# Reordered q, k, v, key rows split between two engines, a deferred mask transfer and moved filler matmuls in a macaron transformer block

## The edit

- ScalarE takes `silus(2)`, `silus(3)` and `magnitudes_h` ahead of `copy_down`.
- q, k and v of the first pair are multiplied ahead of h's transposes of tiles 2 and 3; ScalarE's copies of those, and `downs(3)`, stand later.
- ScalarE writes one copy of the key rows and GpSimd (POOL) the other two; only `scores` waits for these.
- The transfer of the mask rows (1,024 KB written) waits for x and the attention weights. The maxima over the gate and up weights are taken in two pieces, the first after the first transfer.
- `scale` and `rec` of the down weights stand ahead of `add` and `take` of the others.
- Fillers: 16 more between the two products of the fold; 6 become 4 ahead of x's first transposes, 16 become 11 ahead of h's, 16 become 13 ahead of attention's first transposes.

```diff
-WARM_X = [6, 0, 0, 0, 0, 0, 3, 10]
-WARM_H = [16, 0, 0, 0, 0, 0, 4, 8]
+WARM_X = [4, 0, 0, 0, 0, 0, 3, 10]
+WARM_H = [11, 0, 0, 0, 0, 0, 4, 8]
 def chain_of(n):
...
         s_x, s_wgu, s_wdn, s_wa, s_out = sem("x_loaded"), sem("w_gate_up_loaded"), sem("w_down_loaded"), sem("attn_weights_loaded"), sem("stored")
+        s_wgr = sem("w_gate_up_rest_loaded")
         s_guard = sem("least_magnitudes_set")
         s_zero, s_ident, s_const, s_pads = sem("consts_zeroed"), sem("identity_ready"), sem("consts_ready"), sem("w_pads_zeroed")
         s_mrow, s_qmask = sem("mask_row_ready"), sem("q_mask_loaded")
...
         s_qp, s_q1, s_qr, s_q2, s_q3 = sem("q_psum"), sem("q_part1"), sem("q_rest_ready"), sem("q_part2"), sem("q_part3")
         s_v, s_k1, s_kr, s_k2, s_k3 = sem("v_ready"), sem("k_part1"), sem("k_rest_ready"), sem("k_part2"), sem("k_part3")
         s_kTp, s_k = sem("kT_psum"), sem("k_rows_ready")
+        s_kd = sem("diagonal_key_rows_ready")
         s_plp, s_pl = sem("q_rows_psum"), sem("q_rows_ready")
         s_sm, s_smr, s_n1, s_n2 = sem("maximum_psum_written"), sem("maximum_psum_read"), sem("nmax_part1"), sem("nmax_part2")
         s_nl = [sem(f"nmax_rows_loaded{qt}") for qt in range(QT)]
...
         def _(sp):
             whole = GU_TILES * P
             sp.dma_start(W[:, 0:whole].rearrange("p (t k) -> p t k", k=C), w_gate_up[0:whole, :].rearrange("(t p) k -> p t k", p=P)).then_inc(s_wgu, 16)
-            sp.dma_start(W[0:2 * I - whole, whole:whole + C], w_gate_up[whole:2 * I, :]).then_inc(s_wgu, 16)
+            sp.dma_start(W[0:2 * I - whole, whole:whole + C], w_gate_up[whole:2 * I, :]).then_inc(s_wgr, 16)
             sp.dma_start(W[:, 2 * IPAD:2 * IPAD + I], w_down).then_inc(s_wdn, 16)
             for to, of in ((wcd[:, :], wc_down), (wqkv[:, 0:HEADS * HD], wq_up), (wqkv[:, HEADS * HD:], wkv_up), (wproj[:, :], wc_proj)):
                 sp.dma_start(to, of).then_inc(s_wa, 16)
             sp.wait_ge(s_mrow, 1)
+            sp.wait_ge(s_wa, 16 * 4)
+            sp.wait_ge(s_x, 16)
             sp.dma_start(Q[0:MASKROWS, :, :], mask_row[:, :].unsqueeze(1).to_broadcast([MASKROWS, HEADS, T])).then_inc(s_qmask, 16)
             def load_maxima(i, qt):
...
             diagonal = later[:, P:PAIR]
             nc.gpsimd.affine_select(out=diagonal, in_=diagonal, compare_op=ALU.is_ge, fill=NEG, base=0,
                                     pattern=[[-1, P]], channel_multiplier=1).then_inc(s_const, 1)
-            for g in range(1, len(LN_GROUPS)):
+
+            def diagonal_keys(p):
+                pool.wait_ge(s_rstd, 3)
+                pool.wait_ge(s_k, p + 1)
+                keys = K[TERM0:MAX0, :, p * PAIR:(p + 1) * PAIR]
+                nc.gpsimd.tensor_copy(keys[:, 1:3, :], keys[:, 0, :].unsqueeze(1).to_broadcast([MAX0 - TERM0, 2, PAIR])).then_inc(s_kd, 1)
+                pool.wait_ge(s_kd, p + 1)
+
+            roots(1)
+            roots(2)
+            diagonal_keys(0)
+            diagonal_keys(1)
+            for g in range(3, len(LN_GROUPS)):
                 roots(g)
         @block.scalar
...
                 act.wait_ge(s_kTp, p + 1)
                 if p == 0:
                     act.wait_ge(s_pads, 1)
-                terms = kT_ps(p)[TERM0:MAX0, :].unsqueeze(1).to_broadcast([MAX0 - TERM0, 3, PAIR])
-                nc.scalar.copy(K[TERM0:MAX0, :, p * PAIR:(p + 1) * PAIR], terms).then_inc(s_k, 1)
+                nc.scalar.copy(K[TERM0:MAX0, 0, p * PAIR:(p + 1) * PAIR], kT_ps(p)[TERM0:MAX0, :]).then_inc(s_k, 1)
             def exps(u, some=range(HG)):
                 if u >= PR_SLOTS and some[0] == 0:
...
             silus(1)
             copy_xT(2)
             copy_xT(3)
-            copy_down()
             silus(2)
+            silus(3)
             magnitudes_h(0)
             magnitudes_h(1)
-            silus(3)
+            copy_down()
             copy_hT(0)
             copy_hT(1)
             magnitudes_h(2)
             magnitudes_h(3)
             nc.scalar.activation(spare[:, :], half[:, 0:1], ACT.Exp)
             attn_xT(0)
-            copy_hT(2)
             q_part1(0)
-            copy_hT(3)
             q_part1(1)
             q_part2(0)
+            copy_hT(2)
             q_part2(1)
+            copy_hT(3)
             k_rows(0)
             for c in range(5):
                 q_rows(c)
...
             dve.wait_ge(s_pads, 1)
             dve.wait_ge(s_guard, 1)
-            dve.wait_ge(s_wgu, 32)
-            quantize_w("amax", 0)
+            dve.wait_ge(s_wgu, 16)
+            whole = GU_TILES * P
+            nc.vector.tensor_reduce(w_amax[:, 0:whole // BLK], blk(W[:, 0:whole]), AX.X, ALU.max, apply_absolute_value=True)
+            dve.wait_ge(s_wgr, 16)
+            nc.vector.tensor_reduce(w_amax[:, whole // BLK:2 * IPAD // BLK], blk(W[:, whole:2 * IPAD]), AX.X, ALU.max,
+                                    apply_absolute_value=True).then_inc(s_ws["amax"], 1)
             dve.wait_ge(s_x, 16)
             statistics(0)
             moments(0)
...
             shifts(0)
             dve.wait_ge(s_wdn, 16)
             quantize_w("amax", 1)
+            quantize_w("scale", 1)
+            quantize_w("rec", 1)
             quantize_w("add", 0)
-            quantize_w("scale", 1)
             quantize_w("take", 0)
-            quantize_w("rec", 1)
             quantize_x("amax", 0)
             quantize_w("back", 0)
             quantize_x("amax", 1)
...
                     elif at in ST_WIDE:
                         pe.wait_ge(s_attn, 2)
                     elif at == 0:
-                        pe.wait_ge(s_k, UNITS)
+                        pe.wait_ge(s_kd, UNITS)
                         pe.wait_ge(s_v, UNITS)
                     bank = PS[:, st_bank(at), :].rearrange("p (h q) -> p h q", h=HPG)
                     queries = Q[0:KALL, hg * HPG:(hg + 1) * HPG, qt * P:(qt + 1) * P]
...
             def fold():
                 pe.wait_ge(s_wa, 16 * 4)
                 nc.tensor.transpose(PS[0:LAT, 4, 0:C], wcd[:, :], ident[:, :]).then_inc(s_fold, 1)
+                keep_warm(0, 16)
                 pe.wait_ge(s_folded, 1)
                 nc.tensor.matmul(PS[:, 5, 0:NAT], wcdT[:, :], wqkv[:, :], start=True, stop=True).then_inc(s_fold, 1)
...
             h_transposed(1)
             downs(0)
             downs(1)
-            keep_warm(0, 16)
+            keep_warm(0, 13)
             attn_x_transposed(0)
+            queries_keys_values(0)
             h_transposed(2)
             h_transposed(3)
-            queries_keys_values(0)
             downs(2)
-            downs(3)
             pe.wait_ge(s_const, 1)
             k_transposed(0)
-            for c in range(4):
-                place(c)
+            place(0)
+            place(1)
+            downs(3)
+            place(2)
+            place(3)
             keep_warm(5, 2)
             streams(0)
             place(4)
```

## The program it belongs to

```python
def fp4_quant_dequant(x):              # blocks of 16 along the last dim
    scale = max(abs(xb).max(-1) / 6.0, 1e-12)
    return GRID[searchsorted(MID, abs(xb / scale))] * sign(xb) * scale
def ffn(x):                            # H = 128, I = 352
    h = silu(fp4_linear(x, w_gate)) * fp4_linear(x, w_up)
    return fp4_linear(h, w_down)
def attn(x):                           # one k and one v head, shared by 16 query heads
    latent = x @ Wc_down
    q, (k, v) = latent @ Wq_up, split(latent @ Wkv_up)
    return softmax(causal(q @ k.T / sqrt(8))) @ v @ Wc_proj
x = x + 0.5 * ffn(layernorm(x))
x = x + attn(layernorm(x))
x = x + 0.5 * ffn(layernorm(x))
```

## Where the time went without the edit

| what | value |
|---|---|
| time, median of 3 runs | 121.61 us (121.31 to 121.81) |
| the profiled execution: time, span of its slowest core | 121.95 us, 120.1 us (core 7) |
| spans of all cores | 117.5 to 120.1 us |
| mean granted clock, by core | 0.985 on cores 0, 2, 6; 0.971 on the others |
| busy: PE, DVE, ACT, POOL | 79%, 74%, 51%, 12% |
| chain that ended last | PE 53%, DVE 15%, issue 13%, ACT 8%, DMA 6% |

### Profiler output for the unedited kernel

The page is one execution under the profiler, slowest core; times in us unless marked ns, Lnnn a source line. Parts: engine busy times, 40 slices in busy tenths (PEclk is TensorE's granted clock), DMA queues, the critical chain, the costliest instruction groups (busy, mean ns, idle before and its releaser), DMA issues.

```text
span 120.1 us, 2348 instructions; the slowest of 8 cores (117.5 to 120.1 us)
## 1 busy us (share of the span) xinstructions
PE 95.1 (79%) x597; PEld 51.3 (43%) x597; DVE 89.4 (74%) x256; ACT 61.3 (51%) x129; POOL 13.9 (12%) x29
## 2 busy tenths in 40 slices
PE   0295199887998769977589999897898987988792
PEld 0031144553573655755256536333334314644451
DVE  4049897794998376989886897797867787686960
ACT  3100723526172658597396914576787774522330
POOL 6605950000002002000000000010200020100000
PEclk9999855999999999999999999999999999999999
DMA  1899200000000000000000000000000000010001
GB/s 23 212 198 180 49 0 3 0 0 0 0 3 0 5 0 3 0 5 1 3 1 5 0 0 3 0 8 0 6 0 0 0 5 0 0 31 15 0 9 35
DMA packets 3739, 2.41 MB, mean 20 GB/s; under 512 B 656, under 2 KB 3728, under 8 KB 3728
## 3 DMA queue, kind: packets, MB, share of 16 engines
q1 hardware_dynamic: 3200, 2.02, 8.5%
q10 hardware_dynamic: 528, 0.26, 0.9%
HBM read 0.94 MB, written 0.26 MB: 10 GB/s over the span
## 4 chain that ended last, share of the span: by engine, by line
PE 53%; DVE 15%; issue 13%; ACT 8%; DMA 6%; SPq 1%; POOL 1%; DVEq 1%; ACTq 0%; POOLq 0%
PE PS L939 9%; PE PS L1089 7%; DMA w_raw<-w_gate_up 5%; PE PS L962 5%; DVE nmax L721 4%; PE PS L1073 4%; PE PS L963 4%; PE PS L1077 3%; PE PS L1049 3%; PE PS L1010 2%; PE PS L978 2%; ACT PR L439 2%; PE PS L1111 1%; PE PS L1102 1%; PE PS L1047 1%
## 5 line engine op out<-in xcount | busy, mean ns | idle before, releaser
L939 PE MATMUL PS<-ident_bf 128*128 128x512 bf16 x85 | 25.1, 443 | 6.0 <-POOL ident_bf L339 5.3
L721 DVE TENSOR_REDUCE nmax<-PS 128x1 f32<-128x512 f32 (+3 forms) x44 | 25.7, 634 | 4.6 <-PE PS L1049 3.2
L439 ACT ACTIVATE PR<-PS 128x512 f32<-128x512 f32 x40 | 21.8, 598 | 9.0 <-PE PS L1073 6.7
L939 PEld LDWEIGHTS PS<-ident_bf 128*128 128x128 bf16 x85 | 8.9, 109 | 17.0 <-issue 11.3
L324 POOL TENSOR_TENSOR rstd<-var,minus_half 128x1 f32<-128x1 f32 (+2 forms) x7 | 5.0, 709 | 89.8 <-DVE var L573 89.8
L1089 PE MATMUL PS<-PR,V 128*32 128x512 f32 x80 | 10.5, 604 | 0.0
L423 ACT CAST Q<-PS 48x512 bf16<-48x512 f32 x16 | 8.9, 583 | 1.0 <-PE PS L1010 0.8
L1049 PE MATMUL PS<-K,Q 112*128 112x384 bf16 (+1 forms) x32 | 8.8, 297 | 0.0
L1073 PE MATMUL PS<-Q,K 114*128 114x512 bf16 x24 | 7.6, 378 | 1.3 <-DMA Q<-n_part 0.8
L962 PE MATMUL PS<-wT,xqT 128*128 128x352 f32 x16 | 6.4, 483 | 1.9 <-ACT xqT L391 1.8
L1048 PE MATMUL PS<-K,Q 112*128 112x128 bf16 x32 | 7.0, 220 | 0.0
(11 more groups left out here) (134 smaller groups left out, 170.8 us busy)
## 6 DMA issues: line engine op xcount, KB each, us to landing
Q<-mask_row SPq DMA_DIRECT2D x1, 1024.0 KB, 9.4
w_raw<-w_gate_up SPq DMA_DIRECT2D x1, 320.0 KB, 4.8
X<-x ACTq DMA_DIRECT2D x1, 256.0 KB, 6.2
out<-X SPq DMA_DIRECT2D x4, 64.0 KB, 1.6
w_raw<-w_down SPq DMA_DIRECT2D x1, 176.0 KB, 6.6
Q<-n_part SPq DMA_DIRECT2D x8, 4.0 KB, 1.7
wproj<-wc_proj SPq DMA_DIRECT2D x1, 64.0 KB, 5.7
w_raw<-w_gate_up SPq DMA_DIRECT2D x1, 32.0 KB, 6.1
```

The source lines that it names most:

```text
L439: nc.scalar.activation(PR[:, u % PR_SLOTS, hg, :], PS[:, st_bank(at), :], ACT.Exp, scale=SCALE).then_inc(s_exp, 1)
L721: nc.vector.tensor_reduce(nmax[:, qt, h0:h0 + heads], scores, AX.X, ALU.max, negate=True).then_inc(s_smr, 1)
L939: nc.tensor.matmul(PS[:, bank, :].rearrange("p (n c) -> p n c", c=P), ident_bf[:, :], ident_bf[:, :].unsqueeze(1).to_broadcast([P, 4, P]), ...
```

## Timing with the edit

Slower: a run takes 0.58% more time than it did.

Over 20 runs the changed kernel takes 122.26 us (median; 121.03 to 123.48), the kernel before 121.26 us. The ratio of the compared runs is 1.0058, with a 95% interval of 1.0038 to 1.0078: slower by 0.6%, where 117.3 us was forecast. The ratios leave out slow runs (one die over 1% longer at a lower clock, or over 1.5% above the kernel's fastest), which are 5 of the 20 of the changed kernel and 5 of the 10 with the old order of q, k and v, so the table of the experiments has the ratio of the medians of all runs beside them (1.0082 for the change). The profiled execution took 122.44 us; its spans are 117.2 to 120.4 us, and core 2 is the slowest.

What follows compares the result with a forecast made beforehand. One chain through loads, DVE's quantization, PE and ACT's copies was taken to bound the first 46 us. Savings 0.9 + 0.4 + 1.0 + 1.0 + 1.1 + 0.3 = 4.7 us, less 0.4 given back later, left 117.3 us (115.9 to 119.0).

Steps and rivals of the forecast that it cites:

- The clock: Fold and x's transposes: sixteen fillers fill PE's idle stretch, so its clock stays up and PE is ready sooner; 1.0 us.
- the feared case of slow fillers: Fold: clock still low, fillers take 7.2 us instead of 3.6, giving 122.9 us; chance of slower 0.04.
- The loads: Startup: no mask transfer beside the gate and up weights, and maxima begun after the first piece; 0.9 us.
- The two small operations: Quantization on DVE: two small operations moved into DVE's wait for ACT; 0.4 us.
- ScalarE's silu ahead of the down weights' copy, and fewer fillers: h stage: ACT's silus no longer queue behind the copy of the down weights' transposes, with fewer fillers; 1.0 us.
- q, k and v first: Attention: q's first cast started at 40.87 us though x's transposes were copied by 39.3; q, k, v first saves 1.1 us.
- The shorter copy of the key rows: Attention: the shorter copy of the key rows saves 0.3 us.

Runs made afterwards that it cites:

- the first four experiments: Changed kernel with more fillers ahead of x, fillers in both stages, old q, k, v order, or old mask transfer: 121.60, 121.41, 121.71, 123.32 us.

## Afterwards

### Why the prediction was wrong

The forecast was 117.3 us; the change made the kernel slower by 0.6%. Two things did it. The work on the path became only about half a microsecond shorter where 4.7 us were summed up: with an undisturbed clock, attention's first transposes would start at 35.9 us on average (x's first transposes at 18.9 and 17.0 us behind them) instead of 36.8, and all that follows takes 0.3 us longer. And TensorE's clock, which before fell to its lower level on every core during startup, where six of the eight cores lost nothing by it, now falls on about half of the cores in the middle of the path. The second turned a small gain into a loss: with fillers alone (products into a bank that nothing reads) added in PE's idle times of two stages, and the work as changed, the ratio to before went from 1.0058 (1.0038 to 1.0078) to 0.9969 (0.9927 to 1.0010).

**The clock (forecast: 1.0 us gained).** This is the step that failed in its sign. It argued that sixteen fillers inside the fold keep the clock up, so that PE is ready when x is. The fillers do keep it up: they took 3.62 us on seven cores and 3.83 on the eighth, no core of the changed kernel has a low clock between 12 and 18 us, and the feared case of slow fillers (7.2 us) did not come. Two things were missed. First, the old fall was free on six of eight cores, where PE began x's transposes 0.15 us after x was quantized. Core 7, on which the forecast rested, was later by 0.8 us, and core 4 lost 1.0 us, half of it in its first gates. Lines of the kernel before, PE on core 7 and then on core 0:

```profile
20.91 0.38 PE L956 MATMUL PS<-ident,x_quant 128*128 128x128 f32 x2
```

```profile
18.43 0.42 PE L956 MATMUL PS<-ident,x_quant 128*128 128x128 f32 x2 [0.56 <-DVE x_quant L610]
```

Core 0 waits for x; core 7 does not, as its x is there at 19.95 us. Second, a faster PE with fewer fillers waits longer for VectorE. The idle time ahead of x's transposes rose from at most 0.56 us to 1.62 on most cores, and the clock fell behind it on three, at 18 to 24 us, where the gates lie on the path. From x's first transposes to attention's first transposes those cores took 18.1 to 18.3 us instead of 17.0. On two cores, one of them among those three, it fell at 39 to 44 us, behind idle times of 0.79, 0.61 and 1.08 us, and from attention's first transposes to the first product for the row maxima they took 8.7 us instead of 7.1. Counted over all profiled executions with the sixteen fillers in the fold, 14 of 32 cores without more fillers ahead of x had a fall at 18 to 24 us, and none of 24 with them. The page "TensorE: Matmul & The Clock Gate" of the Trainium skill, in its section on psum-queue depth-cycling, tells of a kernel in which frequent short idle times of PE between groups of matmuls make the clock change between its two levels. The traces agree as far as the idle times here are short as well: no single wait of PE ahead of these falls was over 1.63 us.

Over the compared runs of the changed kernel a core without a fall spans 117.7 us on average (57 cores), one with a mean clock near 0.985 119.1 (57), one near 0.97 120.4 (6). In the kernel before, 150 of 152 cores (on the chip of the first four experiments) had a fall, yet span 117.95 us at 0.985 and 118.8 at 0.97. The slowest of eight cores sets the time, so one late fall is enough.

**The loads (0.9 us, with the mask transfer out of the way).** The first maxima came 0.7 us earlier on average (6.71 to 6.03 us), but not by the transfer: with it put back alone they start at 5.83. The traces show most of what is left. The first maxima now wait for the first piece of the gate and up weights alone, and the second lands 0.35 to 0.74 us behind it, 0.45 on average. Both pieces are in at 6.39 us on average, where before it was 6.62; in the other profiles with the first piece read alone it is 6.2 to 6.6, so this last difference may be chance.

**The two small operations (0.4 us gained).** They cost 0.44. VectorE does wait for ACT between maxima and rounding, as core 7 of before shows, but the operations were free where they stood:

```profile
12.71 0.96 DVE L606 SCALAR_TENSOR_TENSOR w_round<-w_mag,w_norm 128x768 f32<-128x768 f32 x1 [0.51 <-ACT w_mag L368]
13.59 0.61 DVE L595 TENSOR_SCALAR w_scale<-w_amax 128x24 f32<-128x24 f32 x1
14.11 0.94 DVE L606 SCALAR_TENSOR_TENSOR w_round<-w_mag,w_round 128x768 f32<-128x768 f32 x1
```

The second rounding starts 1.40 us behind the first with one of them between, and 1.38 without. In front of both, `scale` and `rec` held the first rounding of core 2 back to 11.03 us, though ACT was done at 10.57. With their old order put back, the time from VectorE's first maxima to x quantized went from 12.73 to 12.29 us.

**ScalarE's silu ahead of the down weights' copy, and fewer fillers (1.0 us).** From x's first transposes to attention's, the kernel gained 0.49 us. ACT's silu did go ahead. But the copy of the down weights now stands behind the magnitudes of h, PE waits 0.9 to 1.3 us for it, and its eleven fillers begin after that: h was quantized at 29.98 us on core 2, and its transposes started at 30.45. This is read from the trace and was not tried.

**q, k and v first (1.1 us).** Keys were indeed transposed 1.1 us earlier (4.23 us behind attention's first transposes instead of 5.33). The sum stopped there. The down products of tile 3 had been moved between the second and the third placing of q's rows, and the third waits for that tile's residual, 0.54 us in the trace. From keys to first maxima it took 2.88 us instead of 1.84, and the time from attention's first transposes to the end grew from 81.7 to 82.0 us. With the new order kept and those products moved ahead of the keys, it shrank to 81.4 us, 0.3 under the kernel before; the only other edit of that run was the old order of the small operations, which lie earlier. So there was some gain, and this placement lost it.

**The shorter copy of the key rows (0.3 us).** With the old order it brings the first maxima 0.35 us earlier, and the end not at all (81.7 us from attention's first transposes either way). The later stages take it back; which of their waits does so was not isolated.

By an estimate from these numbers, without any fall the changed kernel would still be near 120.6 us (an undisturbed core with a late load spans 118.6 us, and the time is 2.0 over the span). So of the 5.0 us between forecast and result, about 3.3 are terms sized too large and the rest is the clock. Falls at 56 to 62 us are more frequent with more fillers ahead (7 of 24 cores) than without (2 of 40). The missing early fall alone does not explain it, as none of the 14 cores that had no fall up to 44 us without those fillers fell later; why is open.

### What to carry to other kernels

A low clock is worth what it costs in its stage: compare PE's start with its data's arrival on every core before counting on the gain, as the slowest core is the worst witness. When PE is made faster or its fillers are cut, its idle time elsewhere grows and the fall may move to a stage where it costs more, so the new idle times have to be looked at, and the later stages again once they are filled. An earlier operation counts only as far as the next wait that has not moved with it.

### What the runs showed of the hardware

- The clock fell behind idle times that were short and on some cores only. Ahead of x's transposes, 14 of the 26 cores fell on which PE had waited 1.34 to 1.63 us, and none of the 6 on which it had waited up to 1.07. Cores 3 and 4 of the changed kernel both waited 1.62 us there, and only core 4 fell.
- A transfer writing 1,024 KB into SBUF, issued at 5.1 us beside the last part of the weights' load, did not make VectorE's first use of them later: 5.83 us on average, and 6.03 with it deferred.
- Two dependent VectorE operations leave room between them: one small operation in it cost nothing (1.40 against 1.38 us), and the same moved in front, with its reciprocal, cost 0.44.
